# First experts' weights of both expert stages loaded in the stage ahead of them and split there by GpSimd

**Profile.** One profiled execution on the slowest core, in us unless ns is written; L12 is line 12 of the kernel. 1 busy time (PEld: TensorE's weight loads), 2 busy tenths in 40 slices (PEclk: granted clock), 3 DMA queues, 4 the chain that ended last, 5 costly groups with the idle time before them and its releaser, 6 DMA issues. The chain is left out here.

```text
span 1200.5 us, 20796 instructions
## 1 busy us (share of the span) xinstructions
PE 1101.3 (92%) x7158; PEld 858.9 (72%) x7179; DVE 785.2 (65%) x1903; ACT 564.6 (47%) x980; POOL 596.4 (50%) x502
## 2 busy tenths in 40 slices
PE   6999999999999889899987999789999878989998
PEld 4667777777777547556665998669899764758897
DVE  5467786786777458499955798777888733841112
ACT  2577777777777405334442333353344322434431
POOL 5467766775776235256761334476566504520110
PEclk9999999999999889899998999899999978989999
DMA  6153311321230000022102233624354100010110
GB/s 134 42 148 74 82 41 41 71 52 41 44 79 1 1 1 1 24 61 63 43 2 63 62 85 77 132 57 116 94 125 111 36 1 1 1 54 24 48 36 18
DMA packets 115859, 65.58 MB, mean 55 GB/s; under 512 B 91356, under 2 KB 110921, under 8 KB 115785
## 3 DMA queue, kind: packets, MB, share of 16 engines
q1 hardware_dynamic: 115784, 64.62, 22.7%
HBM read 63.86 MB, written 0.52 MB: 54 GB/s over the span
## 5 line engine op out<-in xcount | busy, mean ns | idle before, releaser
L545 POOL TENSOR_TENSOR l_probs_low<-l_probs,l_probs_high 128x512 fp32r<-128x512 f32 x96 | 127.8, 1331 | 130.2 <-ACT l_probs L504 130.2
L503 ACT ACTIVATE l_probs_high<-ps 128x512 fp32r<-128x512 f32 (+1 forms) x208 | 124.8, 600 | 83.9 <-PE ps L398 82.6
L2340 DVE SCALAR_TENSOR_TENSOR X<-ps,gates,X 128x128 f32<-128x128 f32 x328 | 88.4, 342 | 115.3 <-PE ps L2211 115.0
L615 DVE TENSOR_REDUCE l_mx<-ps 128x1 fp32r<-128x1602 f32 x64 | 116.8, 1825 | 64.4 <-PE ps L375 64.4
L643 DVE TENSOR_TENSOR l_probs_low<-l_probs,l_probs_high 128x512 fp32r<-128x512 f32 (+1 forms) x112 | 118.2, 1061 | 27.2 <-ACT l_probs L504 27.0
L2268 ACT ACTIVATE e_hid<-ps,e_b 128x1024 f32<-128x1024 f32 x68 | 75.9, 1117 | 125.3 <-PE ps L2201 125.3
L2211 PEld LDWEIGHTS ps<-e_w,e_hid 128*128 128x128 f32 x1088 | 125.4, 192 | 5.3 <-ACT e_hid L2268 1.9
L2211 PE MATMUL ps<-e_w,e_hid 128*128 128x128 f32 x1088 | 127.1, 276 | 0.9 <-issue 0.9
L504 ACT ACTIVATE l_probs<-ps 128x512 f32<-128x512 f32 (+1 forms) x208 | 123.9, 596 | 0.0
L1682 POOL TENSOR_TENSOR l_krec<-l_n,nhalf 128x26 f32<-128x26 f32 x16 | 71.6, 4478 | 65.2 <-DVE l_n L1976 65.0
L396 PE MATMUL ps<-l_u_high,l_ctxT_high 97*128 97x512 f32 (+1 forms) x208 | 89.1, 428 | 1.8 <-ACT l_probs L504 0.8
(11 more groups left out here) (367 smaller groups left out, 2464.6 us busy)
## 6 DMA issues: line engine op xcount, KB each, us to landing
l_ctxT<-in_ctxT SPq DMA_DIRECT2D x32, 600.4 KB, 4.8
ctx_nat<-in_ctx SPq DMA_DIRECT2D x16, 576.0 KB
l_ctx<-in_ctx SPq DMA_DIRECT2D x16, 576.0 KB
wide_context<-in_ctx SPq DMA_DIRECT2D x9, 576.0 KB
e_w<-in_w SPq DMA_DIRECT2D x18, 256.0 KB, 3.0
e_w<-in_w SPq DMA_DIRECT2D x64, 64.0 KB, 1.9
e_context<-in_ctx SPq DMA_DIRECT2D x7, 576.0 KB
X<-in_x SPq DMA_DIRECT2D x1, 512.0 KB, 4.0
```

The source lines that it names most:

```text
L503: nc.scalar.activation(ph[0:r, s, :], score, ACT.Exp).then_inc(probs_high, 1)
L545: return nc.gpsimd.tensor_tensor(out, x, high, ALU.subtract)
L615: nc.vector.tensor_reduce(mx[:, b, r:r + 1], ps[:, MAXB:MAXB + 4, :].rearrange("p c n -> p (c n)")[:, 0:CTX + 1], axis=AX.X, op=ALU.max).t ...
L2340: V.scalar_tensor_tensor(out=m.X[:, tile, :], in0=ps[:, bank + tile // 4, (tile % 4) * P:(tile % 4 + 1) * P], scalar=m.gates[:, tile, e:e ...
```

**Starting point.**

| what | value |
|---|---|
| median of 3 runs | 1204.17 us (1197.84 to 1204.45) |
| profiled execution: its own time; its span | 1202.24 us; 1200.5 us |
| TensorE busy | 1101.3 us, 92% of the span |
| VectorE, GpSimd, ScalarE busy | 65%, 50%, 47% |
| mean granted clock of TensorE | 0.962 |
| loads of e0's weights, 64 KB each, and e1's, 256 KB each | 1.9 and 3.0 us from issue to landing |
| wide attention: end of GpSimd's last instruction; of its last addition on VectorE | 628.45 us; 635.36 us |
| small-heads attention ahead of e1: end of GpSimd's last instruction; of ScalarE's last copy | 1064.84 us; 1066.45 us |

**Reference program.**

```python
# block 0: wide attention (16 heads of 64), then 31 routed experts, top 3, and one shared, inner width 128
an = _rmsnorm(attn_out, gamma2)
shared = jax.nn.gelu(an @ sh_w1 + sh_b1, approximate=False) @ sh_w2 + sh_b2
aff = jax.nn.softmax(an @ router_w + router_b, axis=-1)
topv, topi = jax.lax.top_k(aff, K_ACT)
h = jax.nn.gelu(jnp.einsum('bsd,edh->besh', an, re_w1) + re_b1[None, :, None, :], approximate=False)
routed = jnp.einsum('bse,besh,ehd->bsd', gates, h, re_w2) + jnp.einsum('bse,ed->bsd', gates, re_b2)
return shared + routed + an + attn_out
...
# block 1: small-heads attention (16 heads of 8), then 8 routed experts, top 2, and one shared, inner width 512
h = jnp.maximum(jnp.einsum('td,edh->teh', flat, ew1) + eb1[None, :, :], 0.0)
eo = jnp.einsum('teh,eho->teo', h, ew2) + eb2[None, :, :]
```

**Modification.** SyncE issues the loads of the first 4 (e0) and first 3 (e1) experts in the attention stage ahead. GpSimd splits them there: the four of e0 after its last other work, and of e1's three, two between its last reciprocal roots and the third after them. The buffers of e0 are allocated before the wide attention, and those of e1 before the norm that precedes the small-heads attention. The expert stages load and split the remaining experts as before.

```diff
--- before.py
+++ after.py
@@ -852,7 +852,8 @@
                                 ).then_inc(self.probsT_ready.sem, 1)
 
 
-def small_heads_stage(nc, m, name, mask_bf, wo, bo, eps, eps2, gain=None, gain_col=None, angles=None):
+def small_heads_stage(nc, m, name, mask_bf, wo, bo, eps, eps2, gain=None, gain_col=None, angles=None,
+                      ahead=None):
 
 
     ps = m.ps
@@ -874,6 +875,12 @@
                 @block.sync
                 def _(sp):
                     angles.load(sp)
+
+            if ahead is not None:
+                @block.sync
+                def _(sp):
+                    for i in range(ahead.unroll):
+                        ahead.load(sp, i, i)
 
             @block.tensor
             def _(pe):
@@ -1056,9 +1063,15 @@
                     if t >= 4 and gain is not None:
                         gain_row(t - 4)
                 for t in range(PAIRS - 3, PAIRS):
+                    if ahead is not None and t < PAIRS - 1:
+                        ahead.split(pool, t - PAIRS + 3, 0)
                     root(t)
                     if gain is not None:
                         gain_row(t - 1)
+                if ahead is not None:
+                    for i in range(2, ahead.unroll):
+                        ahead.split(pool, i, 0)
+                    ahead.weights_split.wait(pool, 2 * ahead.unroll)
                 if gain is not None:
                     gain_row(PAIRS - 1)
                     gained.wait(pool, PAIRS)
@@ -1273,7 +1286,7 @@
             tally.close(n)
 
 
-def wide_heads_stage(nc, m, dram):
+def wide_heads_stage(nc, m, dram, ahead):
 
 
     ps = m.ps
@@ -1304,6 +1317,8 @@
             def _(sp):
                 for i in range(WIDE_STATS):
                     context.load(sp, i)
+                    if i < ahead.unroll:
+                        ahead.load(sp, i, i)
 
             @block.tensor
             def _(pe):
@@ -2167,8 +2185,6 @@
         with nc.Block() as block:
             @block.sync
             def _(sp):
-                for i in range(unroll):
-                    fl.load(sp, i, i)
                 for i in range(min(2, n_stats)):
                     context.load(sp, i)
                 for e in range(unroll, n_experts):
@@ -2252,7 +2268,7 @@
                 for e in range(n_experts):
                     if e >= unroll:
                         up_made.wait(pool, chunks * (e - unroll + 1))
-                    fl.split(pool, e % unroll, e // unroll)
+                        fl.split(pool, e % unroll, e // unroll)
                     if e % 4 == 3 and 0 <= e // 4 - 2 < n_stats:
                         context.rstd(pool, e // 4 - 2)
                 for i in range(max(0, n_experts // 4 - 2), n_stats):
@@ -2487,22 +2503,23 @@
                 small_heads_stage(nc, m, "a1", m.causal_bf, m.small0[5], None, 1e-5, 1e-5, gain=m.gain1,
                                   angles=Angles(nc, m, m.scoped(c1, "angles"), rope_loads))
             m.AO = s0("AO", [P, PAIRS, D])
-            wide_heads_stage(nc, m, dram)
+            fl = FirstLayers(nc, m, m.scoped(c0, "e0"), 4, 1, dram["w1_0"], dram["w2_0"], dram["b1_0"])
+            wide_heads_stage(nc, m, dram, fl)
             norm_stage(nc, m, "n3", m.AO, m.Y, m.xT, "rms", 1e-5, gain=m.gain2)
-            fl = FirstLayers(nc, m, m.scoped(c0, "e0"), 4, 1, dram["w1_0"], dram["w2_0"], dram["b1_0"])
             experts_stage(nc, m, "e0", 32, 31, 3, m.wr0, m.br0, m.b2_0, True, [m.AO, m.Y], ACT.Gelu, fl, dram)
         c0, s0 = scope()
         with c0:
             l1_stage(nc, m, dram)
+        ahead_of = ExitStack()
+        fl = FirstLayers(nc, m, m.scoped(ahead_of, "e1"), 3, 4, dram["w1_1"], dram["w2_1"], dram["b1_1"])
         c0, s0 = scope()
         with c0:
             m.qT, m.kT, m.V = s0("qT1", [P, ROWS]), s0("kT1", [P, ROWS]), s0("V1", [P, PAIRS, HP, 34])
             norm_stage(nc, m, "n5", m.X, m.Y, m.xT, "ln", 1e-5)
             project_small_heads_stage(nc, m, "p5", [m.wq_e, m.wk_e, m.wv_e], False, [m.bq_e, m.bk_e, m.bv_e])
-            small_heads_stage(nc, m, "a5", m.strided_bf, m.wo_e, m.bo_e, 1e-5, 1e-8, gain_col=m.gain6)
-        c0, s0 = scope()
-        with c0:
-            fl = FirstLayers(nc, m, m.scoped(c0, "e1"), 3, 4, dram["w1_1"], dram["w2_1"], dram["b1_1"])
+            small_heads_stage(nc, m, "a5", m.strided_bf, m.wo_e, m.bo_e, 1e-5, 1e-8, gain_col=m.gain6,
+                              ahead=fl)
+        with ahead_of:
             experts_stage(nc, m, "e1", 9, 8, 2, m.wr1, None, m.b2_1, False, [], ACT.Relu, fl)
         store_stage(nc, m, m.X, out)
```

**Effect.** New time over old: 0.9961, so close to no change.

| | before | after |
|---|---|---|
| median of 13 runs | 1200.26 us (1195.73 to 1204.45) | 1195.64 us (1192.67 to 1198.49) |
| ratio, 95% interval | | 0.9961 (0.9942 to 0.9980) |
| profiled execution: its own time; span | 1202.24 us; 1200.5 us | 1197.53 us; 1195.7 us |
| mean granted clock of TensorE | 0.962 | 0.962 |

A small gain, clear of the noise: 4.6 us by the medians. It is the difference of a larger gain and a loss, and the trace shows both once the span is cut at points that both kernels have. The openings of the two expert stages are measured from the stage's first router product: in e0 (32 experts) to the first up product of the third expert, in e1 (9 experts) to the first down product.

The account below looks back on a forecast made before the run. The prediction took TensorE to bound both expert stages once they run, the change touching only their openings. Terms: -5.9 us (e1, net) + 2.3 - 0.3 (e0) = -3.9 us, that is 1200.3 us; range 1194.5 to 1204.5.

Parts of the forecast that it names:

- e1: the wait for GpSimd goes, 4.1 us: Opening of e1: first product could start when the rows' low part is done, 1069.5 us in place of 1073.69: 4.1 us.
- e1: the slow clock behind the wait goes too, 2.3 us: In e1, the idle gap shrinks to about 0.5 us, so the half-clock stretch after it should go: 2.3 us counted.
- e1: GpSimd's third split closes the attention stage 0.5 us later: Attention ahead of e1: third split ends near 1066.9, where the last copy ended at 1066.45: 0.5 us later.
- The way to a slower kernel: Splits between roots delay the attention's closing chain 2 us, e1's clock still falls, e0 loses 3 us: 1207 us.
- Loads and splits inside the wide attention are free: Wide attention ahead of e0: no cost, as GpSimd is through at 628.45 and the stage ends at 635.36.
- e0: no gain, since VectorE holds the first second-layer product: Opening of e0: products start 1.9 us sooner, but the first down product waits for VectorE until 656.40: no win.
- e0: VectorE is quicker by 0.3 us without GpSimd's splits beside it: Opening of e0: perhaps 0.3 us won from VectorE undisturbed by GpSimd.
- e0: the idle time moves to a worse place and the slow clock with it, +2.3 us: e0: TensorE idles some 5 us ahead of the down product, was 0.92; slow clock moves to dense work: about +2.3 us.

**Why the prediction was right, and where a term was off.**

The change loads the first experts' weights, and has GpSimd split them, in the stage ahead of each expert stage. Forecast were 3.9 us less, 1200.3 us from a median of 1204.17, and a move within 1%. Measured were 1195.64 us against 1200.26 in equal numbers of runs, 4.6 us less, ratio 0.9961 (0.9942 to 0.9980). The main cause is the opening of e1, the stage with 9 experts, from its first router product to its first second-layer product: it took 13.89 us in place of 20.30, as TensorE no longer waited there for GpSimd's splits and no slow clock followed the wait. With the change made in e1 alone the kernel took 1193.88 us, ratio 0.9943. e0, the stage with 32 experts, gave 2.07 us of that back (15.37 us in place of 13.30, from its first router product to the third expert's first product): with the change in e0 alone the kernel was slower, 1201.47 us, ratio 1.0017 (1.0003 to 1.0032). Each opening is one execution, but they repeat: e1's took 13.89, 13.89 and 13.90 us in three of the four kernels with early weights there (16.37 us in the fourth, of which the last section tells), and e0's 13.30 to 13.41 us in three kernels without them and 15.35 and 15.37 us in two with them alone.

- **e1: the wait for GpSimd goes, 4.1 us.** Right: 4.11 us. TensorE's first product started 0.10 us behind the low part of the rows.
- **e1: the slow clock behind the wait goes too, 2.3 us.** Right. From its first product to its first second-layer product the stage took 11.51 us in place of 13.81, 2.30 us less. When the wait stayed but was filled with nineteen products on constants (whose results nobody reads), that stretch took 11.62 us, 2.19 us less. The products behind the gap took 0.40 us each in place of 0.63 (overlap with the next one included). The prediction had read 2.6 us for such a stretch off e0 and counted 2.3 without saying why.
- **e1: GpSimd's third split closes the attention stage 0.5 us later.** This is the term that missed: it cost nothing. The sum compared the split's end with ScalarE's last copy, 1066.45 us in the kernel before. But the stage's last work was TensorE's own products on constants, which ended at 1066.91 us there, about where the split was forecast to end. After, the split ended at 1068.41 and those products at 1068.59 us. The last engine of a stage has to be looked up among all five. Timeline of the kernel before:

```profile
1065.88 1.03 PE L77 MATMUL ps<-causal_bf,ident_bf 128*128 128x512 bf16 x4
1066.08 0.37 ACT L992 ACTIVATE xT<-ps,gain 128x128 f32<-128x128 f32 x1 [0.71 <-PE ps L928]
```

- **The way to a slower kernel: the two splits between the roots delay the attention by 2 us.** They did not: from the end of e0's opening to e1's router passed 407.98 us in place of 407.99. Nor did the clock fall in e1 in that trace (1.00 from 1065 to 1080 us), and e0 lost 2.07 us and not 3.
- **Loads and splits inside the wide attention are free.** Right: the last split ended at 631.33 us and the stage at 635.02, and e0's router started at 645.58 us in place of 645.91.
- **e0: no gain, since VectorE holds the first second-layer product.** Right. It started 10.38 us after the router's first product, against 10.65. With VectorE's release moved ahead of the gates and additions, and all else as changed, it started 6.78 us after the router's first product and the kernel took 1189.90 us, ratio 0.9917 (0.9896 to 0.9938).
- **e0: VectorE is quicker by 0.3 us without GpSimd's splits beside it.** Right: 0.27 us. Its first addition to X took 1.48 us in the three kernels whose splits ran beside it and 1.22 us in the four others, and in the kernel before its second addition, with no split beside it, took 1.22 us as well. The Trainium skill (SBUF — State Buffer, "SBUF: two separate sides") states that a VectorE instruction with two inputs from SBUF and a GpSimd instruction that reads SBUF contend for one pair of ports; the trace agrees by those durations, and in the kernel before GpSimd's cast beside the first addition took 0.78 us where the other three ahead of the first down product took 0.29. First addition, kernel before and kernel after:

```profile
649.53 1.48 DVE L2296 TENSOR_TENSOR X<-X,AO 128x1024 f32<-128x1024 f32 x1
```

```profile
649.19 1.22 DVE L2312 TENSOR_TENSOR X<-X,AO 128x1024 f32<-128x1024 f32 x1
```

- **e0: the idle time moves to a worse place and the slow clock with it, +2.3 us.** Right: the granted clock was 0.50 from 656 to 660 us, and sixteen products took 3.75 us in place of 2.02. With the gap of 5.01 us filled by twenty products on constants they took 2.02 us and the opening was 2.34 us shorter; the kernel took 1193.28 us, ratio 0.9936 (0.9912 to 0.9960). The Trainium skill (TensorE: Matmul & The Clock Gate, "What's actually happening") has the clock switch between 2.4 and 1.2 GHz by how busy TensorE has been; the rows agree, 1.00 with the fillers and 0.50 without, at equal start times.

So -6.41 + 2.07 = -4.34 us from the two openings, and the rest of the traces differs by 0.44 us. With the term for GpSimd's third split at zero the forecast would have been -4.4 us. A difference of 3.9 us is also less than the 6.6 us between the highest and lowest of the first three runs of the kernel before, not hardly more than that spread, as the prediction has it. The predicted time stood 4.7 us above the measured one, mostly because its base, the median of three runs, was 3.9 us above that of thirteen.

**What to carry to other kernels.**

Work that is taken off one engine's wait pays only if nothing else holds the next step. Look two waits ahead: where a second wait ends at a fixed time, the first engine just idles there instead, and a clock that falls behind the longer gap can turn a free saving into a loss. Before moving loads ahead, find the release that comes last; in e0 the early weights alone cost 2.1 us, and with one semaphore increment moved on top of them the opening was 5.4 us shorter than with them alone; products on constants in the open gap were worth 2.3 us.

**What the runs showed of the hardware.**

The slow clock does not need a long gap right ahead of it. In the profiled execution of the kernel with the change in e1 alone (the slowest of its ten, 1200.39 us), TensorE never idled longer than 0.63 us at a time from 1050 us on to e1's up products, and yet the clock was low around 1062 us and again from 1070 us, as its windows show:

```profile
1050.00:1060.00 10.00, 9.75 (x67) 7.71 (x66) 6.67 (x23) 5.33 (x13) 4.36 (x8) 1.00 0.01 3
1060.00:1065.00 5.00, 5.00 (x19) 2.69 (x19) 2.30 (x11) 1.28 (x4) 1.46 (x3) 0.66 0.00 0
1065.00:1070.00 5.00, 4.07 (x23) 1.94 (x20) 0.89 (x5) 1.93 (x4) 2.54 (x4) 1.00 0.00 0
1070.00:1075.00 5.00, 5.00 (x20) 4.32 (x20) 3.88 (x27) 0.96 (x3) 0.00 (x0) 0.55 0.01 3
```

The same code in the kernel with the whole change ran there at 1.00, and e1's opening took 13.89 us there and 16.37 us here. In the kernel with the early release too the clock was 0.50 from 647 to 649 us, behind a gap of 0.44 us. The Trainium skill (TensorE: Matmul & The Clock Gate, "What's actually happening") states that the number of slow products at a kernel's start differs between runs of one kernel; no kernel was traced twice here. What set off these two falls was not tried; a single trace therefore says less about a term of 2 us that rests on the clock than the median of ten runs does. The slow stretches behind long gaps did repeat: seven unfilled gaps of 2.3, 4.3 to 4.6 and 5.0 us stand in the traces of five kernels at the openings, and a stretch at half clock follows each.
